# A two-layer feature-cross kernel: two of four layer-0 tiles as three fp32r passes, and the work around them rearranged

## What was changed

Layer 0's third and fourth tiles (from the fourth strip on) leave fp32. VectorE writes each product of 128x512 into the PSUM bank ps0, ScalarE copies it out as its fp32r high part, VectorE subtracts to get the low part, and TensorE runs three fp32r passes in place of the fp32 matmul. The first two tiles stay fp32 and their product is formed in step m = 5 of the strip before. The far product is formed once per tile of four strips (joint, 128 rows), split, and spread into four strips by twelve transfers. Four tile slots become 9 to 12, the transpose of the next tile goes to slot 7 and into another bank, and the addition of layer 1's sums moves from m = 5 to m = 6. The top network's h1, h2 and y share memory with x_shift and x_four.

```diff
-TILE_SLOTS = (7, 8, 10, 11)
+WHOLE = 2
+SPLIT = ST - WHOLE
+PLAIN_STRIPS = 3
+TILE_SLOTS = (9, 10, 11, 12)
+SPLIT_HIGH_SLOTS = (3, 7)
 FAR_SLOT = 13
-TURN_SLOT = 3
+TURN_SLOT = 7
+JOINT_HIGH_SLOT = 12
-FOUR_SLOT = 11
+FOUR_SLOT = 9
...
# SyncE
+            def load_joint(t):
+                sp.wait_ge(z_far_ready, far_count(t * PER_TILE - 1))
+                at = x_rows[t * PER_TILE, 0:1, :]
+                for side in range(2):
+                    for e in range(BLOCKS):
+                        sp.dma_start(x_far[e * FIELDS:(e + 1) * FIELDS, side]...,
...
+            def spread_far(t):
+                sp.wait_ge(far_ready, far_count(t * PER_TILE))
+                sp.wait_ge(l0_done, t * PER_TILE)
+                for copy in range(FAR_DMAS):
+                    for e in range(BLOCKS):
+                        sp.dma_start(far[copy * FIELDS:(copy + 1) * FIELDS, :, e * P:(e + 1) * P].bitcast(F32),
...
                 load_shift(a)
+                if turn is not None:
+                    load_joint(turn)
+                if a > PER_TILE and a % PER_TILE == 1:
+                    spread_far(a // PER_TILE)
# ScalarE
+            def split_high(a, t):
+                act.wait_ge(l0_done, a)
+                act.wait_ge(z_ready, PIECES * a + 2 + t)
+                nc.scalar.copy(z_hi[:, t], ps0[:]).then_inc(z_hi_ready, 1)
+            def joint_high(t):
...
+                nc.scalar.copy(joint[:, 0], z_far[:]).then_inc(far_hi_ready, 1)
...
+                    if slot in SPLIT_HIGH_SLOTS and PLAIN_STRIPS <= a + 2 < STRIPS:
+                        split_high(a + 2, SPLIT_HIGH_SLOTS.index(slot))
# VectorE, product: piece 0 is now tiles 0 and 1, pieces 1 and 2 one tile each
+                    t = WHOLE + piece - 1
+                    if a >= PLAIN_STRIPS:
+                        if piece == 1:
+                            dve.wait_ge(acc0_done, a)
+                        else:
+                            dve.wait_ge(z_lo_ready, SPLIT * (a - PLAIN_STRIPS) + 1)
+                    nc.vector.tensor_tensor(z[:, t] if a < PLAIN_STRIPS else ps0[:], x_shift[:, s, t], ps_four[:],
                                             ALU.mult).then_inc(z_ready, 1)
+            def split_low(a, t):
+                dve.wait_ge(z_hi_ready, SPLIT * (a - PLAIN_STRIPS) + t + 1)
+                nc.vector.scalar_tensor_tensor(out=z_lo[:, t], in0=ps0[:], scalar=1.0, in1=z_hi[:, t].bitcast(F32),
+                                               op0=ALU.mult, op1=ALU.subtract).then_inc(z_lo_ready, 1)
...
# VectorE, step, after the chained quads of m (a + 2 >= PLAIN_STRIPS)
-                        if m < PIECES:
-                            product(a + 2, m)
-                        if m == 4:
-                            far_low(a + 2)
+                        m == 0: product(a + 2, 1)      m == 1: split_low(a + 2, 0)
+                        m == 2: product(a + 2, 2)      m == 3: split_low(a + 2, 1)
+                        m == 5: product(a + 3, 0)
+                        once per tile: m == 4: joint_product, m == 6: joint_low
-                    if m == (5 if a < STRIPS - 1 else 2) and a >= 1:
-                        add1(a - 1)
                         if m == 6:
+                            if a >= 1:
+                                add1(a - 1)
                             take_cur0(a + 2)
                             add(acc0, acc0_done, a + 2, ps0[:])
# TensorE
             def layer1(a, t):
-                pe.wait_ge(z_ready, PIECES * a + (1, 1, 3, 3)[t])
+                if a >= PLAIN_STRIPS:
+                    if t == 0:
+                        pe.wait_ge(z_lo_ready, SPLIT * (a - PLAIN_STRIPS + 1))
...
+                if a < PLAIN_STRIPS or t < WHOLE:
+                    nc.tensor.matmul(ps0[:], w0[:, t, :], z[:, t, :], start=(t == 0), stop=False)
+                else:
+                    n = t - WHOLE
+                    nc.tensor.matmul(ps0[:], w0_lo[:, n], z_hi[:, n], start=False, stop=False)
+                    nc.tensor.matmul(ps0[:], w0_hi[:, n], z_hi[:, n], start=False, stop=False)
+                    nc.tensor.matmul(ps0[:], w0_hi[:, n], z_lo[:, n], start=False, stop=False)
             def layer1_far(a):
-                pe.wait_ge(far_ready, a + 1)
-                nc.tensor.matmul(ps0[:], w0_far[:], far[:], start=False, stop=True).then_inc(l0_done, 1)
+                if a < PER_TILE:
+                    pe.wait_ge(far_ready, a + 1)
+                else:
+                    pe.wait_ge(far_spread, a // PER_TILE * SPREAD_DMAS * DMA)
+                nc.tensor.matmul(ps0[:], w0_far[:], far[:, a % PER_TILE], start=False, stop=True).then_inc(l0_done, 1)
```

More of the change, by code:

```diff
@@ L51 @@
 ST = 4
-FAR = 0
 QUAD = 4
@@ L79 @@
 FAR_HIGH_SLOT = 7
+JOINT_HIGH_SLOT = 12
 XS_SLOTS = (1, 5, 9, 15)
-FOUR_SLOT = 11
-FIRST_FOUR_SLOT = 8
+FOUR_SLOT = 9
+FIRST_FOUR_SLOTS = (8, 12)
 DMA = 16
@@ L122, in build_cin_tower @@
         w1_lo = sb("w1_lo", [P, FIELDS * MAPS], F32R)
-        x_shift = sb("x_shift", [P, 2, 1 + ST, COLS])
+        x_shift = sb("x_shift", [P, 2, ST, COLS])
+        x_far = sb("x_far", [P, 2, COLS])
         x_four = sb("x_four", [P, 2, COLS])
-        z = sb("z", [P, 1 + ST, COLS])
-        far = sb("far", [3 * FIELDS, COLS], F32R)
+        z = sb("z", [P, ST, COLS])
+        z_hi = sb("z_hi", [P, SPLIT, COLS], F32R)
+        z_lo = sb("z_lo", [P, SPLIT, COLS], F32R)
+        w0_hi = sb("w0_hi", [P, SPLIT, MAPS], F32R)
+        w0_lo = sb("w0_lo", [P, SPLIT, MAPS], F32R)
+        z_far = sb("z_far", [P, COLS])
+        joint = sb("joint", [P, 2, COLS], F32R)
+        far = sb("far", [FAR_ROWS, PER_TILE, COLS], F32R)
         cur0_hi = sb("cur0_hi", [P, CUR, COLS], F32R)
@@ L144, in build_cin_tower @@
         bt2 = sb("bt2", [P, M2])
-        h1 = sb("h1", [P, M1, B])
-        h2 = sb("h2", [P, M2, B])
-        y_sb = sb("y_sb", [1, B])
+        h1 = x_shift[:, 0, 0:M1]
+        h2 = x_shift[:, 1, 0:M2]
+        y_sb = x_four[0:1, 0]
         ps0 = psum("ps0", [P, COLS])
@@ L185, in build_cin_tower @@
         z_ready = sem("z_ready")
+        far_in = [sem(f"far_in{s}") for s in range(2)]
+        joint_in = sem("joint_in")
+        z_far_ready = sem("z_far_ready")
+        w0_split_high = sem("w0_split_high")
+        w0_split = sem("w0_split")
+        z_hi_ready = sem("z_hi_ready")
+        z_lo_ready = sem("z_lo_ready")
         far_hi_ready = sem("far_hi_ready")
         far_ready = sem("far_ready")
+        far_spread = sem("far_spread")
         l0_done = sem("l0_done")
@@ L209, in build_cin_tower @@
         FOUR_DMAS = SHIFTS // ST
-        SHIFT_DMAS = SHIFTS // ST + FAR_ROWS // FIELDS
+        SHIFT_DMAS = SHIFTS // ST
+        FAR_DMAS = FAR_ROWS // FIELDS
+        JOINT_DMAS = 2 * BLOCKS
+        SPREAD_DMAS = FAR_DMAS * BLOCKS
         STORE_DMAS = FOLD + 1
@@ L233, in turned_in, with far_count @@
         def turned_in(a):
-            t, k = divmod(a + PER_TILE - 1, PER_TILE)
+            t, k = divmod(a + PER_TILE, PER_TILE)
             return t if k == 0 and 0 < t < TILES else None
+        def far_count(a):
+            return a + 1 if a < PER_TILE else PER_TILE + a // PER_TILE
         def turn_bank(first, last):
-            return act_sums[:, 0] if (first, last) == (0, 1) else ps0[:]
+            return act_sums[:, 0] if (first, last) == (0, 1) else ps0[:] if first else ps_four[:]
         block = ctx.enter_context(nc.Block())
@@ L296, in load_near @@
                     rows = slice(sq * FIELDS, (sq + 1) * FIELDS)
-                    sp.dma_start(x_shift[rows, a % 2, 1:].rearrange("p t c -> p (t c)"),
+                    sp.dma_start(x_shift[rows, a % 2].rearrange("p t c -> p (t c)"),
                                  bass.AP(at.tensor, at.offset + ST * sq * COLS,
@@ L312, in load_shift @@
                 load_near(a)
[L313 to L317, removed]
+                if a < PER_TILE:
+                    if a >= 2:
+                        sp.wait_ge(z_far_ready, a - 1)
+                    for copy in range(FAR_DMAS):
+                        rows = slice(copy * FIELDS, (copy + 1) * FIELDS)
+                        sp.dma_start(x_far[rows, s],
+                                     bass.AP(at.tensor, at.offset + SHIFTS * COLS, [[COLS, FIELDS], [1, COLS]]),
+                                     ).then_inc(far_in[s], DMA)
+            def load_joint(t):
[3 more added lines that the diff above has]
+                    for e in range(BLOCKS):
+                        sp.dma_start(x_far[e * FIELDS:(e + 1) * FIELDS, side].rearrange("p (k c) -> p k c", c=P),
+                                     bass.AP(at.tensor, at.offset + side * SHIFTS * COLS + e * P,
+                                             [[COLS, FIELDS], [(FIELDS + SHIFTS) * COLS, PER_TILE], [1, P]]),
+                                     ).then_inc(joint_in, DMA)
+            def spread_far(t):
+                sp.wait_ge(far_ready, far_count(t * PER_TILE))
+                sp.wait_ge(l0_done, t * PER_TILE)
```

(140 more changed lines are left out.)

3 lines of the change are left out of this document (1 added, 2 removed).

## The program it belongs to

```
# e: embeddings gathered by ids, [512, 32, 32] (sample, field, dimension)
x0 = prev = e
for W in (filter_0, filter_1):                     # [32*32, 128], [32*128, 128]
    z = einsum('bhd,bmd->bhmd', x0, prev).reshape(b, h * m, d)
    prev = relu(einsum('bpd,pn->bnd', z, W))       # 128 maps
    outs.append(prev)
z = sum(concatenate(outs, axis=1), axis=-1)        # over d: [512, 256]
h = relu(concat([z, dense_ctx]) @ W1 + b1); h = relu(h @ W2 + b2); y = h @ W3
```

## The kernel as it stood

| | |
|---|---|
| median time of 3 runs | 891.02 us (890.76 to 891.11) |
| the profiled execution's own time | 891.34 us |
| its span | 889.5 us |
| granted TensorE clock | 1.0 |
| TensorE (PE) matmul busy | 854.1 us, 96% |
| VectorE (DVE) busy | 749.0 us, 84% |
| ScalarE (ACT) busy | 658.0 us, 74% |
| GpSimd (POOL) busy | 721.7 us, 81% |
| DMA, mean rate | 66 GB/s |
| share of TensorE in the chain that ended last | 94% |

### Its profile

The page is one execution under the profiler, slowest core; times in us unless marked ns, Lnnn a source line. Parts: engine busy times, 40 slices in busy tenths (PEclk is TensorE's granted clock), DMA queues, the critical chain, the costliest instruction groups (busy, mean ns, idle before and its releaser), DMA issues.

```text
span 889.5 us, 13353 instructions
## 1 busy us (share of the span) xinstructions
PE 854.1 (96%) x3482; PEld 648.2 (73%) x3482; DVE 749.0 (84%) x2296; ACT 658.0 (74%) x2200; POOL 721.7 (81%) x452
## 2 busy tenths in 40 slices
PE   0699999999999999999999999999999999999998
PEld 0267777777777777777777777777777777777874
DVE  0457898898988999888998989888989889899883
ACT  2187778777877788777878778777888778777752
POOL 6779988988888888888888888888887767777770
DMA  8770632016330442206330253305411063300000
GB/s 186 158 160 4 154 74 60 15 23 138 71 72 3 98 96 42 68 4 157 70 72 3 49 111 72 72 4 124 98 41 36 11 143 69 69 1 1 1 1 0
DMA packets 41521, 58.51 MB, mean 66 GB/s; under 512 B 22148, under 2 KB 29668, under 8 KB 37349
## 3 DMA queue, kind: packets, MB, share of 16 engines
q1 hardware_dynamic: 36869, 55.07, 27.1%
q0 software_dynamic: 4096, 2.11, 1.9%
q10 hardware_dynamic: 480, 0.49, 0.2%
HBM read 54.49 MB, written 3.15 MB: 65 GB/s over the span
## 4 chain that ended last, share of the span: by engine, by line
PE 94%; POOL 2%; DMA 1%; ACT 1%; issue 1%; DVE 0%; ACTq 0%; SPq 0%
PE vec_sums L671 13%; PE vec_sums L672 13%; PE vec_sums L673 13%; PE act_sums L671 13%; PE act_sums L673 13%; PE act_sums L672 13%; PE ps L661 12%; POOL emb L248 2%; PE ps L665 1%; PE vec_sums L775 1%; DMA x_shift<-x_rows 1%; ACT scaled L415 0%; PE ps L654 0%; DMA emb<-table,ids_sb 0%; DMA bases_sb<-bases 0%
## 5 line engine op out<-in xcount | busy, mean ns | idle before, releaser
L415 ACT ACTIVATE scaled<-act_sums,xs 128x128 f32<-128x128 f32 x2048 | 585.0, 369 | 170.8 <-PE act_sums L673 170.1
L587 DVE SCALAR_TENSOR_TENSOR cur<-vec_sums,xs,cur 128x128 f32<-128x128 f32 x1920 | 522.7, 341 | 38.3 <-PE vec_sums L673 36.7
L260 POOL TENSOR_TENSOR scaled<-scaled 128x1024 f32<-128x1024 f32 x192 | 461.0, 2401 | 96.1 <-ACT scaled L415 90.5
L671 PE MATMUL vec_sums<-w_lo,cur_hi 128*128 128x512 f32 x512 | 251.2, 491 | 0.3 <-DVE cur L587 0.3
L671 PE MATMUL act_sums<-w_lo,cur_hi 128*128 128x512 f32 x512 | 201.5, 394 | 2.9 <-DVE cur_lo L534 1.5
L672 PE MATMUL vec_sums<-w_hi,cur_hi 128*128 128x512 f32 x512 | 200.3, 391 | 0.0
L673 PE MATMUL vec_sums<-w_hi,cur_lo 128*128 128x512 f32 x512 | 200.1, 391 | 0.0
L673 PE MATMUL act_sums<-w_hi,cur_lo 128*128 128x512 f32 x512 | 199.8, 390 | 0.0
L672 PE MATMUL act_sums<-w_hi,cur_hi 128*128 128x512 f32 x512 | 199.5, 390 | 0.0
L248 POOL DMA_INDIRECT emb<-table,ids_sb x128 | 122.9, 960 | 34.7 <-issue 25.3
L661 PE MATMUL ps<-z,w 128*128 128x512 f32 x256 | 130.4, 592 | 2.0 <-DVE z L521 2.0
(11 more groups left out here) (69 smaller groups left out, 310.7 us busy)
## 6 DMA issues: line engine op xcount, KB each, us to landing
x_shift<-x_rows SPq DMA_DIRECT2D x128, 256.0 KB, 5.0
x_four<-x_rows SPq DMA_DIRECT2D x124, 64.0 KB, 2.0
x_shift<-x_rows SPq DMA_DIRECT2D x93, 64.0 KB, 5.2
x_rows<-xt SPq DMA_DIRECT2D x21, 128.0 KB, 2.2
emb<-table,ids_sb POOLq DMA_INDIRECT x128, 2.5
scaled<-w SPq DMA_DIRECT2D x4, 512.0 KB, 6.6
wt<-W_top SPq DMA_DIRECT2D x2, 512.0 KB, 6.0
x_rows<-xt SPq DMA_DIRECT2D x3, 96.0 KB, 2.1
```

Source lines behind the costliest of these rows:

```text
L260: nc.gpsimd.tensor_tensor(total, total, halves[:, n], ALU.add).then_inc(part_added, 1)
L415: last = nc.scalar.activation(scaled[:, p % 2, q, e % 2, i * MAPS:(i + 1) * MAPS], act_sums[:, j % ACT_BANKS, i * MAPS:(i + 1) * MAPS], AC ...
L587: nc.vector.scalar_tensor_tensor(out=cur1[:, c % 2, e, :], in0=vec_sums[:, unit % VEC_BANKS, i * MAPS:(i + 1) * MAPS], scalar=factor(c, QU ...
L671: nc.tensor.matmul(bank, hi, w1_lo[:, maps], start=True, stop=False)
```

## Measured

Slower: a run takes 1.7% more time than it did.

The changed kernel takes 906.45 us (median of 4, 905.79 to 906.95) against 891.07 us before (890.76 to 891.17). The ratio is 1.0173 (95% interval 1.0155 to 1.019): slower by 15.4 us. The span of the profiled execution grew from 889.5 to 905.2 us.

What follows compares the result with a forecast made beforehand. TensorE was taken to bound the kernel, with 94% of the chain that ended last. 891.0 us minus 11.0 saved on TensorE plus 1.5 for waits and a longer start gave 881.5 us, range 878.5 to 888.

Steps and rivals of the forecast that it cites:

- The saving on TensorE: Layer 0, 2 tiles in 29 strips: three fp32r passes replace the fp32 matmul, saving 0.19 us each, 11.0 us in all.
- VectorE's term: VectorE's exchanged products and subtractions, with a quarter of the joint work, add about 0.2 us per strip.
- On average it keeps up: VectorE absorbs about 0.2 us more work per strip, since it had some 2.5 us idle per strip.
- The tight place: Slot 9, first fp32 tile: VectorE ends its second subtraction near 408.1 us, TensorE arrives at 408.2, so no slack.
- the handshake through the bank ps0: Product, high copy, subtraction, twice: VectorE 0.7 us later at slot 9, 29 waits cost 20 us, 900 us; chance slower 0.08.
- The allowance of 1.5 us for waits: Whole kernel: 1.5 us added in all for TensorE's waits at slot 9 and the longer start.

## Review

### Why the prediction was wrong

The kernel became slower because the joint product and above all the joint subtraction, each with both inputs in SBUF, were issued while GpSimd ran an addition of 2.4 us, and waited for its end. The product took 2.4 us and the subtraction 2.5 in place of 0.7 each, once per tile of samples. VectorE then freed a PSUM bank late, TensorE stalled 4.65 us once and 2.0 us six times, and after four of those seven stalls it ran for a while at a lower granted clock. With one operand of each of the two operations taken from PSUM, and all else kept (the product one step later), the kernel took 880.1 us in place of 906.5. (That kernel reads other values than it should; it shows the time alone.) With the inputs left in SBUF and only the subtraction issued earlier, between GpSimd's additions, a kernel that computes the same took 887.6 us.

Point by point:

- **The saving on TensorE was right.** I said that three fp32r passes save 0.19 us on each of 58 tiles, 11.0 us in all. With one operand of both joint operations in PSUM the kernel is 891.19 - 880.12 = 11.1 us faster than before the change, and a tile of samples takes 101.23 us in place of 102.75, which is 0.38 us per strip.
- **VectorE's term is the step that failed.** I said that VectorE has about 0.2 us more work per strip and keeps up on average. I priced the joint operations like the others (about 0.7 us), and spread them over four strips. They took 2.4 and 2.5 us on average, and both fall in one strip of four: 3.6 us more than priced, where a strip had about 2.5 us of idle time. VectorE was busy for 773.2 us, against 749.0 before the change and 746.8 with the two PSUM operands, so the work itself was priced well and the waiting was left out. The trace of before held the warning. There the same addition of 128x512 took 0.68 us in each of 24 cases with its source in PSUM, but 0.68 to 1.68 us with both inputs in SBUF, and the far subtraction of only 32 rows took 0.68 to 1.57 us (ns, shortest/median/longest):

```profile
L544 DVE SCALAR_TENSOR_TENSOR acc<-ps,acc x24: 680/681/682, 60.0 to 830.4; 128x512 f32<-128x512 f32 x24
L544 DVE SCALAR_TENSOR_TENSOR acc<-cur,acc x23: 683/781/1677, 132.2 to 863.1; 128x512 f32<-128x512 f32 x23
L528 DVE SCALAR_TENSOR_TENSOR far<-z,far x32: 682/1097/1571, 40.9 to 822.2; 32x512 fp32r<-32x512 f32 x32
```

  I took the mean of this subtraction, 0.98, as its cost and did not ask why it varied.
- **"On average it keeps up" was the wrong test.** TensorE can run ahead by four PSUM banks only. In the changed kernel VectorE idled 63.4 us in total waiting for TensorE, while TensorE stalled 17.4 us for VectorE.
- **The tight place was rightly seen and did not bind.** I had named the slot of the first fp32 tile, where TensorE needs VectorE's second subtraction, as the place without slack. TensorE's wait there was small (0.2 us in the whole kernel). The rival that I named for a slower time, the handshake through the bank ps0, was the wrong one: with the handshake removed (all four tiles of 128 products in fp32 again) the stalls stayed, and the kernel took 910.2 us. The tight place binds where VectorE is fuller: with the far product formed once per strip again, VectorE was 98% busy in the middle of the kernel, TensorE lost about 0.37 us at the first tile in most strips, and the kernel took 890.5 us.
- **The allowance of 1.5 us for waits was far too small.** From the kernel with PSUM operands to the changed one the span grows by 27.7 us: 17.4 - 0.7 = 16.7 us of it are recorded as TensorE's longer waits for VectorE, and up to 8.5 us are lower clock. The recorded idle time understates a stall a little, and by the starts of the far matmuls the sum closes: 1.0 us lies ahead of the first of them, before any joint work, 8.4 us fall in the first tile with joint work, 2.2 us at each of the six later stalls, and 1.65 us at each of the three later falls of the clock, 27.6 us in all.

The Trainium skill, "SBUF — State Buffer", section "Who interferes with whom", says that VectorE with two SBUF inputs contends with a GpSimd instruction that reads SBUF, that whichever issued first holds the shared ports for its whole instruction, and that issue order decides who blocks. The trace agrees: 2.48 us when issued 0.46 us into GpSimd's addition, 0.67 us when issued between additions, and 0.68 us with one operand in PSUM. One case does not fit the order of issue as the trace records it: in the kernel with all near tiles in fp32, the first tile's subtraction began 0.33 us before GpSimd's addition and still took 3.29 us. There the measurement decides, and who goes first in so close a case stays open.

That the subtraction is the larger of the two joint operations is shown as well. With it alone on a PSUM operand, 887.5 us; with its inputs unchanged but issued ahead of three other operations, where GpSimd gathers, 887.6 us. Why the clock fell after three of the six equal stalls (every second one) and not after the others stays open; it falls or not after the same 2.0 us of idle time. Nor does the kernel settle it: the one with the subtraction alone on a PSUM operand has a first stall of 3.04 us, and it took 886.1 us in two executions at a granted clock of 1.0, and 887.5 to 888.6 us in three at 0.998.

### What to carry to other kernels

Before adding a VectorE operation with both inputs in SBUF to a kernel in which GpSimd adds, look at what GpSimd runs at that moment and starts before the operation is over, and price it as ending with GpSimd's addition, and here 0.55 us more. Issue it in a gap that is long enough: the order of four operations was worth 19 us here, and made the change 3.5 us faster than the kernel before (887.64 against 891.13 us, ratio 0.9955, 0.9939 to 0.9972). Or take one operand from PSUM; what it costs to put the right values there was not measured. A spread between the shortest and the longest of the same instruction is a sign of such a wait, and its mean is no price for a new place.

### What the runs showed of the hardware

- The collision is a wait and not a sharing: its end is tied to the end of GpSimd's addition. In the changed kernel the 14 joint operations took 1.34 to 2.91 us, and each ended 0.54 to 0.56 us after such an addition, whenever it was issued. Two kernels with different loads on VectorE both had TensorE go on 2.42 us after that end.
- GpSimd can be the one that waits. In the kernel with all near tiles in fp32, a joint product began 0.06 us before GpSimd's addition. The product took its 0.68 us, and the addition 2.88 us in place of 2.40:

```profile
627.71 0.68 DVE L626 TENSOR_TENSOR z_far<-x_far 128x512 f32<-128x512 f32 x1
```

```profile
627.77 2.88 POOL L285 TENSOR_TENSOR scaled<-scaled 128x1024 f32<-128x1024 f32 x1
```

- A gather beside the operation is no safe sign. In the same kernel a joint subtraction began during a gather (109.85 to 110.79), GpSimd's addition followed the gather at once, and the subtraction ended only 0.55 us after that addition:

```profile
110.48 3.29 DVE L630 SCALAR_TENSOR_TENSOR joint<-z_far,joint 128x512 fp32r<-128x512 f32 x1
```

```profile
110.81 2.40 POOL L285 TENSOR_TENSOR scaled<-scaled 128x1024 f32<-128x1024 f32 x1
```

- It is not only two-input operations. In the changed kernel the one-input maximum of 128x512 from SBUF to SBUF takes 0.41 us as a rule (median of 8) and took 2.28 us once, from 112.61 to 114.89, issued behind the start of an addition of GpSimd that ran from 112.22 to 114.61. Here the Trainium skill, "SBUF — State Buffer", section "Who interferes with whom", lists tensor_scalar operations like this one among those that can take the shared ports when their operands meet its conditions, and the trace agrees.
- After three of six stalls of 2.0 us, of a TensorE that had been busy without a gap, the granted clock fell; after the other three it did not. After the stall that ended at 329.81, in the stretch from 331.58 to 334.14, matmuls started every 0.43 us in place of 0.23, close to the lower of the two levels, 1.2 GHz against 2.4 GHz, and the fall cost 1.65 us (105.10 - 103.45) beside the stall itself.
